# Where the first score maxima stand among the down products and query projections of a fused transformer kernel

### What does this kernel compute?

```python
def _L0_ffn_ref(x, w_gate, w_up, w_down):
    ...
    o = act_qdq(gate * up)
    return o @ lpbq_dequant(w_down).T          # the down product, 768 -> 256

def _L1_xattn_ref(q, k, v, Wq, bq, Wk, bk, Wv, bv, Wo, bo):
    ...
    Q = proj(q, Wq, bq)                        # the query projection, 256 -> 256
    K = proj(k, Wk, bk)
    V = proj(v, Wv, bv)
    scores = jnp.einsum('bhqd,bhkd->bhqk', Q, K)
    attn = jax.nn.softmax(scores, axis=-1)     # needs the maximum of each row of scores
    ...
x = x + jnp.tanh(g_ffn[0]) * _L0_ffn_ref(_layernorm(x, axis=-1), ...)
x = x + jnp.tanh(g_xattn[1]) * _L1_xattn_ref(_layernorm(x, axis=-1), ctx_1024, ctx_1024, ...)
```

### Which lines change?

On TensorE, the first group of units of a batch moves from ahead of the down product to between its two halves, and the second group moves from right behind the down product to behind the turn and the projection. The wait for batch 0's stack moves with it. On VectorE, the first group's maxima move from ahead of `query_norm` and `query_low` to behind them, just ahead of the residual. The number of units in each group stays: none and 2 in batch 4, 2 and 2 in batches 5 and 6, 2 and 4 in batch 7. For batch 7 the first group also moves between the halves, and the rest stays.

```diff
--- before.py
+++ after.py
@@ -829,9 +829,9 @@
             residual(3)
             o_parts(7)
             for b in range(4, B):
-                first_maxima(b, 0)
                 query_norm(b - 1)
                 query_low(b - 3)
+                first_maxima(b, 0)
                 residual(b)
                 first_maxima(b, 1)
             max_parts(0)
@@ -1538,6 +1538,8 @@
                 pe.wait_ge(s_("oi_used"), b + 1)
                 pe.wait_ge(s_("d_read"), b + 1)
                 for q in range(QT):
+                    if q == 1:
+                        first_maxima(b, 0)
                     n = 0
                     for k in range(IC):
                         for oz, wz in ((0, 0), (0, 1), (1, 0)):
@@ -1579,16 +1581,14 @@
                 last.then_inc(s_("mt_ps"), 1)
 
             for b in range(B - 1):
-                first_maxima(b, 0)
                 down(b)
-                if b == 4:
-                    pe.wait_ge(s_("stack_in0"), 144)
-                first_maxima(b, 1)
                 if b >= 1:
                     turn_query(b - 1)
                 if b >= 2:
                     project(b - 2)
-            first_maxima(B - 1, 0)
+                if b == 4:
+                    pe.wait_ge(s_("stack_in0"), 144)
+                first_maxima(b, 1)
             down(B - 1)
             for n in range(HEADS - 4, HEADS - 2):
                 smax(0, n, 0, 2)
```

### What does the profiler show before the change?

How to read it: one execution, slowest core, us unless ns; L and a number is a source line. 1 busy time by engine, 2 the same in 40 slices (tenths; PEclk the granted TensorE clock), 3 DMA queues, 4 the chain that set the end, 5 groups by cost and what they waited for, 6 DMA issues and landing times.

```text
span 470.6 us, 7799 instructions
## 1 busy us (share of the span) xinstructions
PE 412.1 (88%) x2737; PEld 257.2 (55%) x2737; DVE 364.7 (78%) x754; ACT 327.6 (70%) x470; POOL 139.3 (30%) x120
## 2 busy tenths in 40 slices
PE   2999899789999939988899888999999998869974
PEld 2889688545544414356777653555655554534344
DVE  2789968756877997997886776888898883567997
ACT  3756488686658886867776477787777778329970
POOL 3111199530007786440111114400110100005626
PEclk9999999999999969989999989999999999989999
DMA  7930100613100000000054112122022000000005
GB/s 248 350 108 10 46 0 2 178 36 118 33 3 0 0 1 0 0 1 0 15 139 134 30 33 63 42 67 68 7 62 67 1 0 1 1 0 0 2 0 180
DMA packets 35072, 24.09 MB, mean 51 GB/s; under 512 B 3552, under 2 KB 34400, under 8 KB 34912
## 3 DMA queue, kind: packets, MB, share of 16 engines
q1 hardware_dynamic: 34464, 23.67, 16.9%
q10 hardware_dynamic: 576, 0.00, 0.1%
HBM read 17.37 MB, written 6.29 MB: 50 GB/s over the span
## 4 chain that ended last, share of the span: by engine, by line
PE 56%; DVE 26%; ACT 8%; issue 5%; POOL 2%; DMA 1%; DVEq 0%; SPq 0%; ACTq 0%; POOLq 0%
PE PS L1472 15%; PE PS L1617 7%; PE PS L1568 5%; PE PS L1545 5%; DVE GU L801 5%; PE PS L1605 4%; PE PS L1335 3%; PE PS L1381 3%; PE PS L1363 2%; PE PS L1638 2%; PE PS L1561 2%; DVE gmx L955 2%; PE PS L1395 1%; PE PS L1402 1%; DVE GU L948 1%
## 5 line engine op out<-in xcount | busy, mean ns | idle before, releaser
L801 DVE TENSOR_REDUCE GU<-PS 128x2 f32<-128x512 f32 x128 | 82.0, 681 | 17.7 <-PE PS L1568 16.2
L1472 PE MATMUL PS<-KQ,W 128*128 128x512 f16 x396 | 89.8, 387 | 4.4 <-ACT GU L1174 3.8
L1258 ACT ACTIVATE GU<-PS 128x512 f32<-128x512 f32 x128 | 73.5, 598 | 26.4 <-PE PS L1605 24.7
L1472 PEld LDWEIGHTS PS<-KQ,W 128*128 128x128 f16 x396 | 38.9, 100 | 51.2 <-issue 4.3
L371 POOL TENSOR_TENSOR brstd<-bvare,half 128x2 f32<-128x2 f32 x16 | 11.9, 745 | 163.4 <-DVE bvare L872 105.4
L1568 PE MATMUL PS<-GU 96*128 96x512 f16 x128 | 46.9, 388 | 10.9 <-DVE GU L801 6.5
L1010 ACT ACTIVATE GU<-PS 128x512 f32<-128x512 f32 (+1 forms) x64 | 40.0, 657 | 22.0 <-PE PS L1472 11.6
L1605 PE MATMUL PS<-GU 128*128 128x256 f16 x256 | 48.5, 274 | 1.8 <-ACT GU L1258 1.5
L432 POOL TENSOR_TENSOR GU<-GU 128x1024 int32<-128x1024 int32 x12 | 28.0, 2355 | 32.2 <-DVE GU L706 32.2
L1605 PEld LDWEIGHTS PS<-GU 128*128 128x128 f16 x256 | 22.7, 98 | 21.9 <-ACT GU L1258 7.5
L1617 PE MATMUL PS<-GU 128*32 128x256 f32 x512 | 34.1, 385 | 0.0
(11 more groups left out here) (211 smaller groups left out, 861.7 us busy)
## 6 DMA issues: line engine op xcount, KB each, us to landing
GU<-k_scratch SPq DMA_DIRECT2D x48, 64.0 KB, 2.4
GU<-q_scratch SPq DMA_DIRECT2D x24, 128.0 KB, 2.7
k_scratch<-KQ SPq DMA_DIRECT2D x4, 512.0 KB, 5.4
q_scratch<-KQ SPq DMA_DIRECT2D x32, 64.0 KB, 1.8
out<-H SPq DMA_DIRECT2D x16, 128.0 KB, 1.8
GU<-in_ctx SPq DMA_DIRECT2D x4, 256.0 KB, 3.8
GU<-in_mask_BxS_ik SPq DMA_DIRECT2D x1, 1024.0 KB, 7.8
ui<-in_ctx SPq DMA_DIRECT2D x4, 256.0 KB, 5.9
```

The source lines that it names most:

```text
L801: dve.tensor_reduce(NMX[:, c, 2 * u:2 * u + 2], bank(at + c).rearrange("p (e k) -> p e k", e=2), AX.X, ALU.max, negate=True).then_inc(s_(" ...
L1258: act.activation(PT[:, u, e].rearrange("p c q -> p (c q)"), bank(2 + e), ACT.Exp).then_inc(s_("pt_ready"), 1)
L1472: last = mm(out_, W0[:, n, wz, d * 768 + j * P:d * 768 + j * P + P], XT[xz][:, d, TW * c:TW * c + TW], start=(e == 0 and d == 0), stop=(e ...
```

### What were the times without the change?

| | |
|---|---|
| time, median of 3 runs | 472.12 us (469.47 to 472.56) |
| the profiled execution's own time | 472.42 us, span 470.6 us, granted TensorE clock 0.976 |
| TensorE matmuls busy | 412.1 us (88%) |
| VectorE busy | 364.7 us (77%) |
| ScalarE busy | 327.6 us (70%) |
| chain that ended last | TensorE 56%, VectorE 26%, ScalarE 8% |
| down products, L1545 | 288 matmuls, 32.6 us busy, from 215.4 to 265.8 us |
| units of maxima, L1568 (all batches) | 128 matmuls, 46.9 us busy, 10.9 us idle before |
| maxima on VectorE, L801 (all batches) | 128 reductions, 82.0 us busy, 681 ns each |

### What was expected?

The prediction took waits between TensorE and VectorE ahead of each down product to lie on the path. Three savings of 0.95 us gave 2.9 us, 472.1 - 2.9 = 469.2 us; it predicted 469.3 us, range 467.0 to 471.5.

### Faster or slower?

The edit saved 0.6% of the run time.

The changed kernel took 469.94 us (median of 20 runs, 465.75 to 471.14), the kernel before 472.12 us (20 runs, 469.47 to 472.98). The ratio is 0.994, with a 95% interval of 0.9921 to 0.9959, so about 2.8 us less. The two medians differ by only 2.2 us: the times of both kernels fall into two groups, and a median depends on how many runs lie in each. The profiled execution took 467.4 us, its span was 465.5 us and its granted clock 0.98.

The account below looks back on a forecast made before the run.

Parts of the forecast that it names:

- the pieces of a batch on TensorE: Batch 5, one down product to the next: two halves, two pairs, turn and projection, together 7.0 us against 7.95 before.
- three such savings: Stretch from about 242 to 266 us: three times 0.95 us gives 2.9 us.
- the broken run of matmuls: Lone products behind a wait last 0.39 us each, against starts 0.22 us apart: about 0.3 us more for each batch.
- batch 4's gain: Batch 4 gains similarly, as turn and projection now cover the 0.50 us wait for the DMA of the stacked queries.
- VectorE's 6.5 us: In a batch, VectorE's norm, low parts, two pairs of maxima, residual and statistics take 6.5 us, which just fits.
- the other outcome: Residual, statistics and second pair slip past the next product's middle; three batches each lose some 0.8 us: 474.5 us.
- this forecast of the margin: VectorE's first pair of maxima ends some 0.25 us before the down product does.
- nearly all of it: Last down product and last maxima move forward, so nearly all of the 2.9 us reaches the end: 469.2 us.

Follow-up runs that it names:

- the first comparison: The changed kernel against the kernel before, 20 runs each: 469.94 us against 472.12 us, ratio 0.994 (0.9921 to 0.9959).
- the second: The changed kernel unaltered, run again on another chip against the kernel before: 469.72 us against 471.19 us, ratio 0.9962 (0.9938 to 0.9987).

### Why was the prediction right?

**The main cause.** TensorE no longer waits for VectorE's score maxima ahead of each down product. Before, the second group of units and the next batch's first group met there, four in a row on two banks of PSUM, and the third and fourth waited 0.43 and 0.21 us for VectorE, which read the first two only behind its residual and its statistics. So each batch took 7.95 us: the down product (3.94 us), VectorE's residual (0.76), statistics (about 1.6 with the gaps) and two maxima (1.21), and one more unit (0.39). The change puts one pair into the middle of the down product, so that VectorE reads one pair while TensorE computes something else. The stretch from batch 4's down product to the end of batch 7's went from 27.95 to 25.00 us, which is 2.95 us less, and 24.99 us when the changed kernel was run again. The section "Matmuls" of the Trainium skill's page "Perfetto Trace Analysis" says that independent matmul groups should rotate through different PSUM banks so that the read-out of one overlaps the next group's matmuls. The traces agree and add that two banks are enough here if enough other work of TensorE stands between the pairs: half a down product (1.97 us), or turn and projection (2.17 us), left no wait in the changed kernel. Behind batch 7's down product only the turn (0.44 us) stands between the last two pairs, and there TensorE still waits 0.81 and 0.21 us, before and after the change.

**The size of the gain.** The prediction added up the pieces of a batch on TensorE (halves of 1.97 us, two pairs of 0.44, turn 0.44, projection 1.73) to 7.0 us against 7.95, and took three such savings for 2.9 us. The chain of waits afterwards shows just these pieces, 6.97 us in sum, and nothing of VectorE between them. The term that would have been missed by adding up idle time alone is the broken run of matmuls: the two waits are 0.64 us, the period shrank by 0.98. The prediction had this term, at about 0.3 us. The rest is that a matmul behind a wait takes its full 0.39 us on the path, where one of a run is followed after 0.22.

**Which part does it.** The prediction took both moves together. Moved without the second group, the first pair (into the middle of the down product, with VectorE's new order) gave a stretch of 25.52 us, that is 2.4 of the 2.95 us. The second group moved alone, behind the projection, gave 28.35 us and 473.14 us, no gain, since the four units still met. Its part in the change is to cover the wait for the DMA of the stacked queries in batch 4: 0.35 us of idle time and 0.52 us of the stretch, once the first pair has moved. The prediction credited batch 4's gain to covering this wait of 0.50 us. Its size came out, but its reason was incomplete: before the change VectorE's maxima set batch 4's period too. With VectorE's order alone changed the wait for the DMA was 0.20 us and the period stayed at 7.95 us, and with the wait covered but the pairs together (the second group moved alone) it was 8.08 us. So the projection right behind the down product is no cause of the gain.

**VectorE has the time.** The prediction saw VectorE's 6.5 us fit into a batch of 7.0 us, and left the other outcome, a residual that comes late behind its maxima, outside its range. It had VectorE's first pair end 0.25 us ahead of the down product, and this forecast of the margin was too small: the trace has 0.52 to 0.67 us idle ahead of each residual in batches 5 to 7. So the residual wasn't late. Even with VectorE's order left as it was, the stretch was 25.12 us, because the idle time only moved ahead of the maxima. VectorE's new order was worth 0.12 us there and 0.57 us at the start of the attention; alone, without TensorE's change, it did nothing (27.94 us).

**How much reaches the end.** The prediction took nearly all of it. The attention's first unit starts 31.41 us after the start of the stretch, against 34.36 before (272.51 - 238.15), so the 2.95 us are still whole there. From the end of the last down product to the last gate and up product it is 155.03 us (417.21 - 262.18) against 154.86 (420.96 - 266.10): next to nothing is given back. In time, the first comparison gave 2.8 us less (1.9 to 3.7), the second 1.8 (0.6 to 2.9), and the prediction of 2.8 to 2.9 lies in both, at the upper end of the second. How close the first came owes something to luck. Both kernels' times fall into a lower and an upper group; in the first comparison 8 of 20 runs of the changed kernel and 3 of 20 of the kernel before lay in the lower one, in the second 4 of 12 and 10 of 23. Compared group by group, the changed kernel's medians lie 3.1 and 1.8 us lower in the first comparison and 2.6 and 1.6 us in the second. So it is faster in either group, but the times don't fix the gain to better than about a microsecond; the 2.95 us are what the traces show. The two profiled spans differ by 5.1 us, and that isn't all the change: 0.97 us of it lie ahead of the stretch, where the two programs are the same, 2.95 in it, -0.17 behind it, and 1.35 from the start of the last gate and up product on, where the granted clock fell in the profiled run of before (0.66 over 5 us) and not in that of after.

**What stays open.** With VectorE's order left as before, four runs had a median of 466.87 us, and with the first pair alone moved 467.76 us, both below the changed kernel's 469.94 and 469.72. Their traces show no shorter stretch (25.12 and 25.52 us), but they show where the granted clock fell. Two places behind the stretch divide the profiled runs: the projection behind the second attention's first scores (eight matmuls in 1.89 us, or in 3.0 to 3.6 us where the clock fell) and the last gate and up product (23.1 to 23.2 us, or 24.4 to 25.5). The kernel before and the changed kernel when run again (469.80 us) had both falls. The first pair moved alone (467.99 us) had only the second; VectorE's order left as before (468.48 us) and the changed kernel the first time (467.40 us) had only the first. So each of the two kernels with the shorter times was profiled with one fall, while the changed kernel's medians lie at its run with both.

The times of the changed kernel fall into two groups, 465.8 to 467.4 us at a mean granted clock near 0.98 and 469.6 to 471.1 us at one near 0.97, with 12 of 32 runs in the first. All four runs of either of those kernels lie at 469.2 us or below with a clock of 0.974 to 0.98. Whether such small shifts in time make the clock fall less often, or whether four runs were too few to meet the other group, wasn't settled. Six idle matmuls in the 1.5 us wait ahead of the last gate and up product made the changed kernel 2.15 us faster by the medians (467.57 us against 469.72), but its runs still fell into two groups. Its profiled run was of the lower group and had neither fall. The fall at the projection could make the upper one, but no run of that group was profiled, so this isn't shown.

### What carries over to other kernels?

Where one engine fills a few buffers and another empties them, look at where the groups of such units meet in the streams, not only at where each stands: two pairs back to back wait where two pairs with enough other work between them do not. Price a wait by the whole period from one repeat to the next, not by the idle time that the rows show, since it also breaks a pipelined run. When two profiled runs differ by more than the stretch that was changed, compare the starts of the same instruction in both, stage by stage, before crediting the change with it.

### What did the runs show of the hardware beyond that?

The granted clock of TensorE differed between runs of the same kernel at the same place. Behind a wait of 1.51 us ahead of the last gate and up product, four matmuls of 128x512 took 1.02 us in one run of the changed kernel and 1.87 us in another; the first is at the upper level of the clock (2.4 GHz), the second at the lower (1.2 GHz), and the whole product took 23.2 and 25.4 us. With idle matmuls in 1.3 us of that wait it took 23.2 us. Another fall stood at the projection behind the first scores of the attention: eight matmuls took 3.55 us there in the changed kernel and 1.89 us in the kernel with only the first pair moved, both behind a wait of 1.91 us. The section on the clock gate (Part 1) of the Trainium skill's page "TensorE: Matmul & The Clock Gate" says that the number of slow matmuls at the start varies from run to run of the same kernel. The two runs of the changed kernel show such a difference late in a kernel, with 2.2 us between them.
